# Two gather columns in 64, moved from GpSimd's indirect DMAs to row-by-row DMAs of SyncE and ScalarE

**Trace summary.** How to read it: one execution, slowest core, us unless ns; L and a number is a source line. 1 busy time by engine, 2 the same in 40 slices (tenths; PEclk the granted TensorE clock), 3 DMA queues, 4 the chain that set the end, 5 groups by cost and what they waited for, 6 DMA issues and landing times. The chain is left out here.

```text
span 4114.7 us, 58807 instructions
## 1 busy us (share of the span) xinstructions
PE 2425.2 (59%) x15151; PEld 2169.3 (53%) x15151; DVE 1434.1 (35%) x5192; ACT 908.7 (22%) x2191; POOL 3042.4 (74%) x3141
## 2 busy tenths in 40 slices
PE   6666766676666666766635545555454545454545
PEld 5665666666666656666634444444444444444444
DVE  4444445444544444454421222222222222222222
ACT  2333333333333333333311111111111111111111
POOL 4777777777777777777757777777777777777774
PEclk8787788778778778787855655565565556555656
DMA  5333433343344334433312222222222222222221
GB/s 193 108 106 113 121 111 106 113 126 109 103 121 124 106 111 121 114 106 114 108 48 55 62 57 57 57 62 56 57 57 62 57 56 57 62 56 57 57 62 42
DMA packets 184292, 356.80 MB, mean 87 GB/s; under 512 B 59246, under 2 KB 61305, under 8 KB 184136
## 3 DMA queue, kind: packets, MB, share of 16 engines
q0 software_dynamic: 100096, 205.20, 19.7%
q1 hardware_dynamic: 81498, 147.76, 11.0%
q10 hardware_dynamic: 2542, 2.39, 0.2%
HBM read 329.51 MB, written 25.60 MB: 86 GB/s over the span
## 5 line engine op out<-in xcount | busy, mean ns | idle before, releaser
L533 POOL DMA_INDIRECT both_got<-table,both_idx x3128 | 3017.8, 965 | 1018.9 <-issue 939.2
L592 PE MATMUL both_window<-both_hot,both_got 128*128 128x64 f32 x3128 | 693.0, 397 | 974.8 <-issue 621.4
L592 PEld LDWEIGHTS both_window<-both_hot,both_got 128*128 128x128 f32 x3128 | 639.5, 303 | 1046.7 <-issue 740.0
L618 DVE TENSOR_TENSOR sums<-both_window,sums 128x64 f32 x782 | 175.5, 224 | 1637.9 <-PE both_window L592 1477.8
L592 PE MATMUL both_window<-both_hot,both_msg 128*128 128x64 f32 x3128 | 462.1, 298 | 226.8 <-issue 145.8
L592 PEld LDWEIGHTS both_window<-both_hot,both_msg 128*128 128x128 f32 x3128 | 443.6, 219 | 251.9 <-issue 162.5
L611 DVE TENSOR_TENSOR both_msg<-both_ps_p,both_got 128x512 f32<-128x512 f32 x391 | 269.4, 689 | 801.6 <-DMA both_got<-table,both_idx 404.2
L578 PE MATMUL both_ps_p<-wm,both_eaT 128*128 128x128 f32 x3128 | 489.4, 308 | 0.0
L571 PE MATMUL both_ps_e<-ident,both_ea 128*128 128x128 f32 x1564 | 291.2, 316 | 330.4 <-DMA both_ea<-in_edge_attr 303.1
L578 PEld LDWEIGHTS both_ps_p<-wm,both_eaT 128*128 128x128 f32 x3128 | 456.5, 224 | 0.0
L565 ACT ACTIVATE both_msg<-both_msg 128x512 f32<-128x512 f32 x391 | 246.2, 630 | 924.5 <-DVE both_msg L611 923.2
(11 more groups left out here) (123 smaller groups left out, 1672.6 us busy)
## 6 DMA issues: line engine op xcount, KB each, us to landing
both_ea<-in_edge_attr SPq DMA_DIRECT2D x390, 256.0 KB
both_got<-table,both_idx POOLq DMA_INDIRECT x3128, 2.5
xb<-in_x SPq DMA_DIRECT2D x24, 256.0 KB, 6.0
table<-tb SPq DMA_DIRECT2D x24, 256.0 KB, 4.0
both_xb<-in_x SPq DMA_DIRECT2D x24, 256.0 KB
x_dram<-both_x SPq DMA_DIRECT2D x24, 256.0 KB
table<-both_u SPq DMA_DIRECT2D x24, 256.0 KB
both_x<-x_dram SPq DMA_DIRECT2D x24, 256.0 KB
```

The costliest lines, as they stand in the source:

```text
L533: pool.indirect_dma_start(out=got[:, s, j, :], out_offset=None, in_=table, in_offset=bass.IndirectOffsetOnAxis(ap=idx[:, s, j:j + 1], axis ...
L592: last = pe.matmul(win_sum[k % 2], rows, hot[:, k % 4, j, :], start=(j == 0), stop=(j == J - 1))
L618: dve.tensor_tensor(to, win_sum[k % 2], to, ALU.add).then_inc(flushed, 1)
```

**Timings so far.**

- time, median of 3 executions: 4117.55 us (4113.93 to 4118.17)
- the profiled execution: span: 4114.7 us (no time of its own is listed beside the three above)
- layer 0: first to last add of gathered rows: 79.4 to 2053.3 us
- first to last indirect DMA of both layers: 71.5 to 4075.8 us
- busy share in 1000 to 1900 us (layer 0): PE 68%, DVE 47%, ACT 32%, POOL 76%
- busy share in 3000 to 4000 us (layer 1): PE 51%, DVE 22%, ACT 12%, POOL 76%
- DMA share in the same two stretches: 40% and 22%

**Computes.**

```python
# layer 0
msg    = relu(concat([x[src], edge_attr]) @ W_msg + b_msg)
summed = segment_sum(msg, dst, N); counts = segment_sum(ones, dst, N)
h      = concat([x, summed / max(counts, 1)]) @ W_upd + b_upd
x1     = norm(x + relu(layer_norm(h) + x))
# layer 1
hW     = gelu(layer_norm(x1)) @ W_conv
agg    = segment_sum(hW[src] * coef, dst, N)        # and self loops
f      = gelu(gelu(layer_norm(x1 + agg + b_conv) @ W1 + b1) @ W2 + b2)
out    = norm(x1 + x1 + f)
```

**Patch.** In group k with k % 16 = 15 the fourth column is no longer gathered by GpSimd but fetched by SyncE, and in those with k % 16 = 7 (from k = 23 on) by ScalarE: 24 and 23 columns in each layer. The indices of these columns are loaded at the start into `rows2`, on one partition. In each step SyncE loads 9 indices (ScalarE 10) into registers and issues as many one-row DMAs of 512 B with the register as the row's address, into its own 128-row buffer `single`, three steps ahead of the group; after the last row it waits until all have landed. ScalarE copies the buffer into its slot of `got` two steps ahead of the group, and the users of the slot wait for that copy too. The second path of the program (`apart`), which these inputs don't take, is left as it was.

```diff
+SHIFT = (0, PACE // 2)
+SINGLE_COLS = [len(range(PACE - 1 + shift, GROUPS, PACE)) for shift in SHIFT]
+STEP_ROWS = (9, 10)
+EARLY = 3
-    whole = (GROUPS - 1 + min(lags) - head) // PACE
+    whole = (GROUPS - 1 - PACE - head) // PACE
-        row = sb("row", [1, SUMS])
+        rows2 = sb("rows2", [2, SUMS])
+        row = rows2[0:1, :]
+        xsrc = [rows2[1:2, w * GROUPS * P // PACE:][:, 0:cols * P].bitcast(I32).rearrange("a (m r) -> a m r", r=P)
+                for w, cols in enumerate(SINGLE_COLS)]
+                        if w == 1:
+                            for to, shift, cols in zip(xsrc, SHIFT, SINGLE_COLS):
+                                singles = src[shift * GROUP:(shift + cols * PACE) * GROUP].rearrange(
+                                    "(m g p j) -> g j m p", g=PACE, p=P, j=J)[PACE - 1, J - 1]
+                                with nc.allow_non_contiguous_dma("a column of single indices"):
+                                    act.dma_start(to, singles.rearrange("(a m) p -> a m p", a=1)
+                                                  ).then_inc(singles_in, 16)
+            if singles:
+                single = [sb(L + f"single{w}", [P, D], F32, ph) for w in range(2)]
+                single_in = [[sem(f"single_in{w}{r}") for r in range(4)] for w in range(2)]
+                single_ok = [sem(f"single_ok{w}") for w in range(2)]
+                single_put = [sem(f"single_put{w}") for w in range(2)]
+
+            def fetcher(k):
+
+                for w, shift in enumerate(SHIFT):
+                    if singles and k % PACE == (PACE - 1 + shift) % PACE and 0 <= k - shift < SINGLE_COLS[w] * PACE:
+                        return w
+                return None
+
+            def columns(k):
+
+                return J if fetcher(k) is None else J - 1
+
+            def column_of(w, i, k):
+
+                return i + (k - SHIFT[w]) // PACE
...
-                for j in range(J):
+                for j in range(columns(k)):
...
+            def fetch_singles(w, eng, i, k):
+
+                k_from = k - SHIFT[w]
+                if not is_loop(i) and not 0 <= k_from < SINGLE_COLS[w] * PACE:
+                    return
+                m, first_row = column_of(w, i, k), STEP_ROWS[w] * (k_from % PACE)
+                rows = range(first_row, min(P, first_row + STEP_ROWS[w]))
+                if rows:
+                    at = xsrc[w][0:1, bass.ds(m, 1), rows.start:rows.stop].rearrange("a m r -> a (m r)")
+                    nodes = nc.values_load_multi_w_load_instructions(
+                        at, engines=[eng.engine], min_val=0, max_val=N - 1,
+                        skip_runtime_bounds_check_because="the indices are those of nodes")[1]
+                    if first_row == 0 and (is_loop(i) or k_from >= PACE):
+                        eng.wait_ge(single_put[w], m)
+                    for p, node in zip(rows, nodes):
+                        eng.dma_start(single[w][p:p + 1, :], table[bass.ds(node, 1), :]).then_inc(single_in[w][p % 4], 16)
+                if k_from % PACE == PACE - 1:
+                    for r in range(4):
+                        eng.wait_ge(single_in[w][r], (m + 1) * (16 * P // 4))
+                    eng.sem_inc(single_ok[w], 1)
...
+            def put_single(i, k):
+
+                w = fetcher(k)
+                if w is None:
+                    return
+                s = k % SLOTS
+                act.wait_ge(single_ok[w], column_of(w, i, k) + 1)
+                if not se.first(i, k, SLOTS):
+                    after(act, turn_act, got_used, se.done(i, k - SLOTS))
+                act.copy(got[:, s, J - 1, :], single[w][:]).then_inc(single_put[w], 1)
...
-                dve.wait_ge(got_in[s], se.landed(i, k, SLOTS, 16 * J))
+                dve.wait_ge(got_in[s], landed(i, k))
+                w = fetcher(k)
+                if w is not None:
+                    dve.wait_ge(single_put[w], column_of(w, i, k) + 1)
...
+                stages["sp"] = stages["sp"] + [(-EARLY, lambda i, k: fetch_singles(0, sp, i, k))]
+                stages["act"] = [(-2, put_single)] + stages["act"] + [
+                    (-EARLY, lambda i, k: fetch_singles(1, act, i, k))]
```

More of the change, by code:

```diff
@@ L264, in build @@
             id_t, id_ev, small_t, small_ev = sem("id_t"), sem("id_ev"), sem("small_t"), sem("small_ev")
-            flag_ok, srcf_ok = sem("flag_ok"), sem("srcf_ok")
+            flag_ok, srcf_ok, singles_in = sem("flag_ok"), sem("srcf_ok"), sem("singles_in")
             x_in = [sem(f"x_in{s}") for s in range(8)]
@@ L308, in _ @@
                         sp.wait_ge(tab_out[s], 16 * len(range(s, BATCHES, 4)))
+                    sp.wait_ge(singles_in, 32)
                 @block.gpsimd
@@ L322, in _ @@
                                      ).then_inc(srcf_ok, 1)
-                    pool.memset(row[:], 0.0).then_inc(zero_ok, 1)
+                    pool.memset(row, 0.0).then_inc(zero_ok, 1)
                     pool.memset(sums[:], 0.0).then_inc(zero_ok, 1)
@@ L496, in build, with edge_stages @@
             sem.join()
-        def edge_stages(layer, ph, sem, se):
+        def edge_stages(layer, ph, sem, se, singles):
             L = sem.name
@@ L525, in edge_stages, with landed, rows_by @@
             got_used = add_ok if layer == 0 else seg_ok
+            if singles:
[12 more added lines that the diff above has]
+                return i + (k - SHIFT[w]) // PACE
+            def landed(i, k):
+                def rows_by(n):
+                    return 16 * sum(columns(m) for m in range(n % SLOTS, n + 1, SLOTS))
+                if not is_loop(i):
+                    return rows_by(k)
+                return i * (rows_by(k + se.unroll) - rows_by(k)) + rows_by(k)
             def gather(i, k):
@@ L540, in gathers_end @@
                 for s in range(SLOTS):
-                    pool.wait_ge(got_in[s], 16 * J * len(range(s, GROUPS, SLOTS)))
+                    pool.wait_ge(got_in[s], landed(0, max(range(s, GROUPS, SLOTS))))
                 nums = [s.num for s in got_in]
@@ L552, in lay_indices @@
                 if not se.first(i, k, SLOTS):
-                    after(act, turn_act, got_in[s], se.landed(i, k - SLOTS, SLOTS, 16 * J))
+                    after(act, turn_act, got_in[s], landed(i, k - SLOTS))
                 act.copy(idx[:, s, :], srci[:, bass.ds(se.item(i, k), 1), :].rearrange("p a j -> p (a j)")
                          ).then_inc(idx_ok, 1)
+            def put_single(i, k):
[7 more added lines that the diff above has]
+                act.copy(got[:, s, J - 1, :], single[w][:]).then_inc(single_put[w], 1)
             def copy_edges(i, k):
@@ L585, in segment @@
                 else:
-                    pe.wait_ge(got_in[k % SLOTS], se.landed(i, k, SLOTS, 16 * J))
+                    pe.wait_ge(got_in[k % SLOTS], landed(i, k))
+                    w = fetcher(k)
+                    if w is not None:
+                        pe.wait_ge(single_put[w], column_of(w, i, k) + 1)
                 se.reuse(pe, flushed, i, k, 2)
@@ L1099, in together @@
                 se, st = Steps(PACE, 2 * PACE), Steps(1, 2)
-                stages, gathers_end, flushed, counted, seg_ok = edge_stages(layer, ph, sem, se)
+                stages, gathers_end, flushed, counted, seg_ok = edge_stages(layer, ph, sem, se, True)
                 def summed(eng, turn, i, k):
@@ L1138, in apart @@
                 se = Steps(SLOTS, SLOTS)
-                stages, gathers_end, flushed, counted, seg_ok = edge_stages(layer, ph, sem, se)
+                stages, gathers_end, flushed, counted, seg_ok = edge_stages(layer, ph, sem, se, False)
                 moved = sem("moved")
```

**After the run.** New time over old: 1.3059, so slower.

| | before | after |
|---|---|---|
| time, median of 4 | 4117.62 us (4113.93 to 4118.17) | 5374.44 us (5371.57 to 5381.05) |
| ratio | | 1.3059 (95% interval 1.3042 to 1.3076) |
| profiled execution: span | 4114.7 us | 5373.2 us |
| first indirect DMA | 71.5 us | 98.8 us |
| start of layer 1 (SyncE issues the DMA of its first weights) | 2085.5 us | 3087.5 us |

The kernel became slower by 1257 us: 1002 us in layer 0 with its start (3087.5 - 2085.5) and 256 us in layer 1. The page of the changed kernel has busy times and, for GpSimd and for the transposes of the edges, busy, mean ns and the idle time before; they answer to the earlier trace rows.

The account below looks back on a forecast made before the run. The prediction took GpSimd's indirect DMAs to bound both layers, with SyncE and ScalarE narrowly fitting beside them: 4117 - 119 (94 columns fewer) + 20 (stalls and start) = 4018 us, range 3990 to 4400.

Parts of the forecast that it names:

- GpSimd as the bound before, 1.265 us a column: GpSimd's indirect DMAs bound both layers, hardly waiting for anyone; each column less saves 1.265 us, 94 columns 119 us.
- A row's issue at 0.28 + 0.15 to 0.2 us: One-row DMAs on SyncE and ScalarE: 0.28 us from one to the next, plus 0.15 to 0.2 for the computed address.
- Its share of the index load, for which I have no row and estimate 0.05: Register loads on SyncE and ScalarE: an unmeasured 0.05 us a row, making about 0.5 us a row, 64 us in all.
- The way to the other side that the prediction named: Slow index loads make a row 0.65 us and SyncE the bound; about 4500 us; chance of any slowdown over 0.2%: 0.37.
- ScalarE, whose computing overlaps, about as much: ScalarE computes while its row DMAs issue, so it needs about SyncE's 75 us per 16 groups, within GpSimd's 78.4.
- The eight slots absorb the lag of single steps: The eight slots of gathered rows were to hide single late steps of SyncE and ScalarE; no separate size given.
- The allowance of 20 us for stalls and the start: Some 20 us taken off the 119 us gain, for stalls at the ends of columns and at the start.

**Why the prediction was wrong.**

The main cause: every step's load of 9 or 10 indices into registers, mostly 2.03 us on SyncE and 1.19 or 2.37 us on ScalarE, stands in line with the issue of 9 or 10 rows, 3.6 to 3.8 us, and the sum made both engines' programs longer than GpSimd's gathers. With the registers loaded once per layer and used in every step, the kernel took 4185.8 us instead of 5374.4. That edit also saved 0.1 us of register operations a row, about half as much as the loads, and no run separates the two. With all loads and a tenth of the rows the kernel took 4180.4 us, so the loads without the rows don't make it either.

- GpSimd as the bound before, 1.265 us a column: right. Where the new engines kept up, 47 columns less per layer made layer 1 shorter by 64 us (59 forecast).
- A row's issue at 0.28 + 0.15 to 0.2 us: right, slightly too high. Rows follow one another at 0.42 us on SyncE ((3.56 - 0.22) / 8) and 0.40 us on ScalarE ((3.78 - 0.21) / 9).
- "Its share of the index load, for which I have no row and estimate 0.05": this is the step that failed. Measured, 2.03 / 9 = 0.23 us a row on SyncE in most steps, and 0.12 or 0.24 on ScalarE. The whole row came to 0.645 us on SyncE and 0.62 us on ScalarE, not 0.5, so 128 rows take 83 and 79 us, not 64. GpSimd's period was to be 78.4 us and SyncE's some 75; the margin on which the forecast rested was 3 us wide, and the term without a row was too low by 0.18 x 128 = 23 us.
- The way to the other side that the prediction named, a row of 0.65 us by slow index loads, therefore came true, and its time of 4500 us was still 870 us short. It priced SyncE alone, with periods of 92 us in layer 0 and 86 in layer 1. With SyncE's column alone they were 109.0 and 85.9 us, and the kernel took 4867.4 us: layer 1 was priced right, and in layer 0 SyncE's waits for other engines were left out. Two more steps were wrong behind it.
- "ScalarE, whose computing overlaps, about as much" as SyncE's 75 us: its computing overlaps, its waits don't. ScalarE issues rows between waits for other engines, in program order, and each wait holds the rows, each batch of rows with its load the next copy. With ScalarE's column alone, 16 groups took 105.6 us in layer 0 and 93.6 in layer 1, and the kernel 4917.0 us.
- "The eight slots absorb the lag of single steps": they hold gathered rows, not edges. SyncE's edge loads came behind the rows in its program and arrived late; TensorE's wait for them rose from 303.1 to 953.6 us. With these loads two groups earlier in the program the changed kernel took 5109.1 us, 265 less; and with the registers also loaded once, 4018.6 us. That this is the number of the forecast is luck: that kernel leaves out the loads and fetches other rows, its start cost 28 us where 20 were allowed, and its columns gave 126 us where 119 were forecast.
- The allowance of 20 us for stalls and the start: the first gather alone came 27 us later, behind the DMAs of single indices, which held ScalarE for 23 us.

The Trainium skill, "DMA: Bandwidth & Descriptors", section "Latency and other measured facts", puts the floor of such a register load at about 600 ns; this trace agrees, with 0.63 us for the shortest, which loads two registers. The Trainium skill, "Runtime: NRT & Kernel Launch", section "Instruction fetch mechanics", gives about 200 ns a register for loads from HBM. Here, from SBUF, SyncE's 2.03 us for nine and ScalarE's 2.37 us for ten are somewhat above it, and SyncE's shorter loads of 0.9 to 1.0 us and ScalarE's of 1.19 us are well below it.

What stays open: why a load of the same size takes about 1.0 or 2.0 us on SyncE and 1.2 or 2.4 us on ScalarE was not tried, nor whether earlier edge loads take the last 65 us from the kernel with the loads alone. How much a second buffer would give back of SyncE's wait for ScalarE's copy (24.6 us of the 122.5 in the period shown) wasn't tried either. Nor was TensorE's part in layer 0: its mean granted clock there was 0.67 of full speed (1000 to 2000 us, TensorE busy 57% of the time), against 0.80 before (1000 to 1900 us, busy 68%), both means between its levels of 1.2 and 2.4 GHz, and a matmul of the edge features took 380 ns on average instead of 308.

**What to carry to other kernels.**

When work is moved to an engine that "only issues DMAs", add up its whole program for one period, with register loads, issues and the waits in between, and compare it with the period of the engine that is relieved; where the margin is smaller than a term without a measured row, that term decides. One indirect DMA fetched 128 rows in 1.265 us of GpSimd's time, and the same rows one by one took 79 to 83 us of another engine's. Whatever that engine prefetches must stand ahead of the new work in its program by more than the new work's length.

**What the runs showed of the hardware.**

- A load of 9 or 10 registers from SBUF held SyncE for 0.9 to 1.0 or 2.0 us and ScalarE for 1.2 or 2.4 us in the periods looked at; the rarest took up to 4.0 us on SyncE.
- A one-row DMA with a register address took 0.40 to 0.42 us from one to the next, of which 0.21 to 0.23 are the DMA instruction itself. Where the address was not computed anew, it took 0.30 to 0.32 us.
- 12,032 such DMAs left the length of GpSimd's indirect DMAs alone: median 944 ns before, in the changed kernel and in the run with the registers loaded once and the edge loads ahead.
- Two DMAs that fetched 47 x 128 indices of 4 bytes as single elements held ScalarE's queue for 23.2 us.
